# Experts one step later, first f16 weight halves rounded by ScalarE, and separate orders for even and odd steps

**Trace summary.** One profiled execution on the slowest core, in us unless ns is written; L12 is line 12 of the kernel. 1 busy time (PEld: TensorE's weight loads), 2 busy tenths in 40 slices (PEclk: granted clock), 3 DMA queues, 4 the chain that ended last, 5 costly groups with the idle time before them and its releaser, 6 DMA issues.

```text
span 477.4 us, 11873 instructions; the slowest of 8 cores (459.9 to 477.4 us)
## 1 busy us (share of the span) xinstructions
PE 401.6 (84%) x4122; PEld 334.2 (70%) x4122; DVE 361.6 (76%) x859; ACT 349.4 (73%) x744; POOL 303.8 (64%) x300
## 2 busy tenths in 40 slices
PE   0838077999999999998999899989998999888675
PEld 0525064887788788877897789777977797677453
DVE  4455487589968996899789978897889888995413
ACT  1876075688878897889788978897889788985330
POOL 3474455459776977787687868696769676642000
PEclk9966675799999999999999999999999999999755
DMA  8978984145754556555645483558348310000000
GB/s 146 259 127 225 209 292 100 34 158 101 197 120 181 104 168 140 180 110 145 166 154 125 116 206 108 149 112 220 90 137 196 67 37 1 3 1 1 0 1 22
DMA packets 19466, 58.60 MB, mean 123 GB/s; under 512 B 2312, under 2 KB 6864, under 8 KB 17360
## 3 DMA queue, kind: packets, MB, share of 16 engines
q1 hardware_dynamic: 14800, 43.16, 29.9%
q0 software_dynamic: 4608, 14.68, 18.4%
HBM read 72.21 MB, written 0.31 MB: 152 GB/s over the span
## 4 chain that ended last, share of the span: by engine, by line
PE 40%; DVE 27%; ACT 11%; issue 11%; DMA 7%; POOL 2%; SPq 1%; DVEq 0%; ACTq 0%; POOLq 0%
DVE conv L1008 9%; PE z_out_ps L1514 7%; DVE neg_P L1078 6%; PE expert_ps L1296 5%; PE expert_ps L1312 5%; DMA x_other<-in_x 4%; ACT L649 4%; PE z_out_ps L1504 3%; ACT hidden L649 2%; DVE attn_sum L1120 2%; PE z_out_ps L1339 2%; DVE end_decay_scaled L1059 2%; DVE M_A L1051 2%; PE qk_ps L1339 2%; ACT y_squares L770 2%
## 5 line engine op out<-in xcount | busy, mean ns | idle before, releaser
L724 ACT CAST BT_XT<-inv_BT_XT 128x384 f16<-128x384 f32 x160 | 69.1, 488 | 21.9 <-PE inv_BT_XT L1434 12.8
L1078 DVE TENSOR_TENSOR neg_P<-inv_B,level_masks 128x512 f16<-128x512 f32 (+1 forms) x112 | 72.3, 645 | 11.8 <-PE inv_BT_XT L1434 6.1
L496 POOL TENSOR_TENSOR expert_lo<-expert_raw,expert_hi 128x512 f16<-128x512 f32 x64 | 72.6, 1154 | 13.1 <-DMA expert_hi<-in_wffn 8.4
L557 POOL TENSOR_TENSOR y_rms<-y_mean_sq_eps,minus_half 128x4 f32<-128x4 f32 x16 | 20.1, 1257 | 88.7 <-DVE y_mean_sq_eps L1107 88.7
L485 POOL TENSOR_TENSOR w_lo<-w_raw,w_hi 128x512 f16<-128x512 f32 x48 | 54.3, 1158 | 5.5 <-DMA w_raw<-in_wattn 5.5
L1008 DVE SCALAR_TENSOR_TENSOR conv<-qk_ps,conv_w,conv 128x255 f32<-128x255 f32 (+2 forms) x96 | 41.5, 474 | 1.4 <-ACT conv L670 0.8
L1008 DVE SCALAR_TENSOR_TENSOR conv<-v_ps,conv_w,conv 128x255 f32<-128x255 f32 (+2 forms) x96 | 41.6, 475 | 0.4
L649 ACT ACTIVATE hidden<-expert_ps,b 128x256 f32<-128x256 f32 x64 | 30.6, 478 | 14.2 <-PE expert_ps L1296 14.0
L538 POOL TENSOR_TENSOR M_lo<-M_A,M_hi 128x512 f16<-128x512 f32 x16 | 18.4, 1153 | 34.1 <-ACT M_hi L713 34.1
L1514 PE MATMUL z_out_ps<-w_out_scaled,yT 128*128 128x256 f32 x128 | 36.9, 414 | 3.8 <-DVE attn_sum L1120 2.2
L980 DVE TENSOR_TENSOR hidden_lo<-hidden,hidden_hi 128x256 f16<-128x256 f32 x64 | 33.9, 530 | 6.4 <-ACT hidden_hi L652 5.3
(11 more groups left out here) (289 smaller groups left out, 1369.7 us busy)
## 6 DMA issues: line engine op xcount, KB each, us to landing
expert_raw<-in_wffn SPq DMA_DIRECT2D x16, 1024.0 KB, 8.4
w_raw<-in_wattn SPq DMA_DIRECT2D x16, 768.0 KB, 6.1
expert_hi<-in_wffn POOLq DMA_DIRECT2D x16, 512.0 KB, 7.1
w_hi<-in_wattn POOLq DMA_DIRECT2D x16, 384.0 KB, 4.9
decay_rows<-decay_scratch SPq DMA_DIRECT2D x16, 256.0 KB, 4.4
w_out_raw<-in_wattn SPq DMA_DIRECT2D x16, 256.0 KB, 4.3
gin_rows<-gin_scratch SPq DMA_DIRECT2D x16, 128.0 KB, 3.8
x_other<-in_x SPq DMA_DIRECT2D x7, 256.0 KB, 9.3
```

The source lines that it names most:

```text
L496: g.tensor_tensor(el[:, u % ERING, cols], eraw[:, u % ERAW, cols], eh[:, u % ERING, cols], ALU.subtract).then_inc(s_elo, 1)
L724: a.copy(XX[(k + 1) % 2][:, 2 * w:2 * w + 2], b_X[:, 2 * w:2 * w + 2, 0:P + HALF]).then_inc(s_X, 1)
L1078: v.tensor_tensor(nP[:, :, 0:wd], b_B[:, :, 0:wd], nmask[:, k:k + 1, 0:wd].to_broadcast([P, 4, wd]), ALU.mult).then_inc(s_nP, 1)
```

**Old kernel.**

| | before |
|---|---|
| time, median of 3 runs | 479.0 us (477.13 to 479.1) |
| time of the profiled execution | 479.31 us |
| its span on the slowest core (core 3) | 477.4 us |
| spans of the eight cores | 459.9 to 477.4 us |
| mean granted TensorE clock of the cores | 0.918 (core 3) to 0.949 |
| busy on core 3: PE, DVE, ACT, POOL | 401.6, 361.6, 349.4, 303.8 us |

**Task.**

```python
xn = layernorm(x)                                    # x: 8 x 256 x 256
# attention: 16 key heads, 32 value heads of 128, gated delta rule
conv = silu(causal_conv(xn @ W_qkv.T, conv_w))       # 4 taps
q, k, v = split(conv); q, k = l2norm(q), l2norm(k)
beta = sigmoid(xn @ W_b.T); decay = exp(-exp(A_log) * softplus(xn @ W_a.T + dt_bias))
for t in range(T):
    state = state * decay[t]
    delta = (v[t] - k[t] @ state) * beta[t]
    state = state + outer(k[t], delta)
    o[t] = q[t] @ state
y = o * silu(xn @ W_z.T)
s = (y * rsqrt(mean(y * y) + 1e-6) * norm_w) @ W_out.T
# ffn: 8 experts of 1024, top 2, gelu is the exact one
probs = softmax(gelu(xn @ rw1) @ rw2); wgt, idx = top_k(probs, 2)
for e in range(8):
    Ye = gelu(xn @ w1[e] + b1[e]) @ w2[e] + b2[e]
    Ce = gelu(b1[e]) @ w2[e] + b2[e]
    active = any(idx[..., k] == e)                   # over all sequences
    out += active * wgt[..., k:k+1] * where(idx[..., k] == e, Ye, Ce)
x = x + s * silu(out)
```

**Patch.** The experts' work is shifted by one step: hidden chunks in steps 1 to 16, products in steps 3 to 17, bias sums in steps 2 to 16, and the other sequences in the even steps 2 to 14. The high halves of heads 0 and 1 and of the first expert unit are no longer loaded by casting DMAs but rounded by ScalarE from the raw tiles. The load of another sequence is issued before the decay rows of its step instead of at the end. Each of the four computing engines gets one order for even steps and another for odd ones. The arithmetic of every output is unchanged. Of the orders, GpSimd's and TensorE's are shown in full, the others in part.

```diff
--- before.py
+++ after.py
@@ -31,6 +31,8 @@
 W1 = KH * I
 HRAW = 2
 HRING = 3
+EARLY_HEADS = 2
+EARLY_UNITS = 1
 ERAW = 2
 ERING = 4
 EARLY = 4
...
@@ -359,34 +363,40 @@
...
+        def cast_number(n, slots, first):
+
+            return sum(1 for m in range(first, n + 1) if m % slots == n % slots)
+
         def chunk(s, i):
 
-            e, odd = divmod(s, 2)
-            if e >= NE or i >= (IC - EARLY if odd else EARLY):
+            e, late = divmod(s - 1, 2)
+            if e < 0 or e >= NE or i >= (IC - EARLY if late else EARLY):
                 return None
-            return IC * e + EARLY * odd + i
+            return IC * e + EARLY * late + i
 
         def product_of(s):
 
-            e, odd = divmod(s - 2, 2)
-            return e if odd == 0 and 0 <= e < NE else None
+            e, late = divmod(s - 3, 2)
+            return e if late == 0 and 0 <= e < NE else None
 
         def bias_of(s):
 
-            e, odd = divmod(s - 1, 2)
-            return e if odd == 0 and 0 <= e < NE else None
+            e, late = divmod(s - 2, 2)
+            return e if late == 0 and 0 <= e < NE else None
 
         def pair_of(s):
 
-            p, even = divmod(s + 1, 2)
-            return p if even == 0 and 0 < p < NPAIR else None
+            p, odd = divmod(s, 2)
+            return p if odd == 0 and 0 < p < NPAIR else None
 
         def split_unit(s):
 
             return s if s < 2 * NE else None
 
-        def drive(step):
+        def drive(even_step, odd_step):
             for s in range(STEPS):
+                step = odd_step if s % 2 else even_step
+
                 def at_lag(lag, stage, *args):
                     if 0 <= s - lag < NJ:
                         j = s - lag
@@ -438,6 +448,7 @@
                     sp.dma_start(A["dscr"], dcut[0:NV, :]).then_inc(s_dst, 16)
                     sp.dma_start(A["gscr"], gb[0:NV, P:2 * P]).then_inc(s_dst, 16)
                     sp.wait_ge(s_dst, 32)
+                load_pair(s)
                 at_lag(0, load_rows)
                 if s == 0:
...
                     load_expert(s + 1)
-                load_pair(s)
-
-            drive(step)
+
+            drive(step, step)
...
@@ -459,13 +469,13 @@
             g = nc.gpsimd
 
             def cast_head(h):
-                if h < NHK:
+                if EARLY_HEADS <= h < NHK:
                     for s in (s_raw[0], s_raw[1], s_z):
                         before(pool, s, h - HRING + 1)
                     g.dma_start(wh[:, h % HRING], A["wattn"][h][:, 0:FW]).then_inc(s_whd[h % HRING], 16)
 
             def cast_expert(u):
-                if u < 2 * NE:
+                if EARLY_UNITS <= u < 2 * NE:
                     if u >= ERING:
                         e = (u - ERING) // 2
                         if u % 2 == 0:
@@ -478,9 +488,11 @@
             def head_lo(h, part):
                 if h >= NHK:
                     return
-                if part == 0:
+                if h < EARLY_HEADS:
+                    pool.wait_ge(s_hr, HPARTS * h + part + 1)
+                elif part == 0:
                     pool.wait_ge(s_wld[h % HRAW], 16 * (h // HRAW + 1))
-                    pool.wait_ge(s_whd[h % HRING], 16 * (h // HRING + 1))
+                    pool.wait_ge(s_whd[h % HRING], 16 * cast_number(h, HRING, EARLY_HEADS))
                 cols = slice(part * PART, (part + 1) * PART)
                 g.tensor_tensor(wl[:, h % HRING, cols], wraw[:, h % HRAW, cols], wh[:, h % HRING, cols],
                                 ALU.subtract).then_inc(s_wlo, 1)
...
+                if u < EARLY_UNITS:
+                    pool.wait_ge(s_er, PARTS * u + part + 1)
+                elif part == 0:
                     pool.wait_ge(s_eld[u % ERAW], 16 * (u // ERAW + 1))
...
@@ -559,7 +573,6 @@
             g.memset(epst[:], 1e-5).then_inc(s_cst, 1)
             g.memset(mhalf[:], -0.5).then_inc(s_cst, 1)
             pool.wait_ge(s_cst, 2)
-            cast_head(0)
             rstd_of(slice(0, NT), 0)
             g.memset(phalf[:], 0.5).then_inc(s_cst, 1)
             g.memset(ones[:], 1.0).then_inc(s_cst, 1)
@@ -570,30 +583,47 @@
             pool.wait_ge(s_cst, 8)
             for part in range(HPARTS):
                 head_lo(0, part)
-            cast_head(1)
...
-            def step(s, at_lag):
+
+            def even_step(s, at_lag):
+                cast_expert(s + 1)
+                pair_rstd(s)
                 cast_head(s + 2)
-                cast_expert(s + 1)
+                at_lag(1, A_lo)
+                at_lag(1, cross_lo)
+                head_lo(s + 1, 0)
+                head_lo(s + 1, 1)
+                head_lo(s + 1, 2)
+                at_lag(0, qk_lo)
                 at_lag(1, w_out)
                 expert_lo(s, 0)
                 expert_lo(s, 1)
-                pair_rstd(s)
+                at_lag(2, rms)
                 at_lag(1, M_lo)
+                at_lag(0, E_strict)
                 expert_lo(s, 2)
                 expert_lo(s, 3)
+                at_lag(0, k_norm)
+
+            def odd_step(s, at_lag):
+                cast_head(s + 2)
                 head_lo(s + 1, 0)
+                at_lag(1, M_lo)
+                at_lag(1, A_lo)
+                at_lag(1, cross_lo)
+                expert_lo(s, 0)
+                expert_lo(s, 1)
+                expert_lo(s, 2)
                 head_lo(s + 1, 1)
                 head_lo(s + 1, 2)
-                at_lag(1, A_lo)
-                at_lag(1, cross_lo)
+                expert_lo(s, 3)
+                cast_expert(s + 1)
                 at_lag(0, qk_lo)
                 at_lag(2, rms)
                 at_lag(0, E_strict)
                 at_lag(0, k_norm)
-
-            drive(step)
+                at_lag(1, w_out)
+
+            drive(even_step, odd_step)
...
@@ -604,6 +634,20 @@
                 before(act, s_h1, p)
                 src, dst = (tiles(b_qk), xh) if p == 0 else (tiles(b_e), xoh)
                 a.copy(dst[:].rearrange("p k (t c) -> p t k c", t=NT), src).then_inc(s_xh, 1)
+
+            def early_head(h):
+                if h < EARLY_HEADS:
+                    act.wait_ge(s_wld[h % HRAW], 16 * (h // HRAW + 1))
+                    for part in range(HPARTS):
+                        cols = slice(part * PART, (part + 1) * PART)
+                        a.copy(wh[:, h % HRING, cols], wraw[:, h % HRAW, cols]).then_inc(s_hr, 1)
+
+            def early_expert(u):
+                if u < EARLY_UNITS:
+                    act.wait_ge(s_eld[u % ERAW], 16 * (u // ERAW + 1))
+                    for part in range(PARTS):
+                        cols = slice(part * PART, (part + 1) * PART)
+                        a.copy(eh[:, u % ERING, cols], eraw[:, u % ERAW, cols]).then_inc(s_er, 1)
 
             def router_hidden(p):
                 ready(act, s_h1, p)
@@ -636,6 +680,7 @@
 
             def gelu_b1(s, i):
                 if s == 0 and i == 0:
+                    act.wait_ge(s_c2, 64)
                     a.activation(gb1[:], b1[:], ACT.Gelu).then_inc(s_gb, 1)
                     act.wait_ge(s_gb, 1)
                     a.copy(gb1s[:, :, 0], gb1[:]).then_inc(s_gb, 1)
@@ -776,54 +821,87 @@
                     ready(act, s_bTp, 0)
                     a.copy(biasr[:], b_v[0:NE, 0:H]).then_inc(s_bT, 1)
 
+            early_head(0)
...
-            def step(s, at_lag):
-                route(s)
-                at_lag(2, D_hi, 0)
+            def even_step(s, at_lag):
+                gelu_b1(s, 0)
                 if s == 0:
                     decays_b()
+                at_lag(2, D_hi, 0)
                 at_lag(1, A_hi)
+                at_lag(0, silu_z)
+                at_lag(2, D_lo, 0)
+                at_lag(0, newest, 0)
+                at_lag(1, M_hi)
+                early_head(s + 1)
+                at_lag(1, cross_hi)
+                at_lag(2, right_side, 1)
+                at_lag(1, grow, 0)
+                at_lag(0, newest, 1)
+                at_lag(2, D_hi, 1)
+                at_lag(1, grow, 1)
+                at_lag(0, silu, 0)
+                at_lag(0, squares)
+                at_lag(1, grow, 2)
+                at_lag(0, qk_hi)
+                at_lag(2, D_lo, 1)
+                at_lag(1, grow, 3)
+                at_lag(0, silu, 1)
+                hidden(s, 0)
+                at_lag(2, y_square)
+                early_expert(s)
+                hidden(s, 1)
...
+            def odd_step(s, at_lag):
+                route(s)
+                at_lag(1, A_hi)
+                at_lag(2, D_hi, 0)
...
-            def step(s, at_lag):
-                route_part(s, 0)
+            def even_step(s, at_lag):
                 at_lag(1, matrix_MA)
                 pair_stats(s)
-                route_part(s, 1)
                 at_lag(1, end_decay)
                 at_lag(2, residual, 0)
...
+            def odd_step(s, at_lag):
+                route_part(s, 0)
+                at_lag(1, matrix_MA)
+                route_part(s, 1)
+                at_lag(1, mask, 0)
```

(215 more changed lines are left out.)

7 lines of the change are left out of this document (3 added, 4 removed).

**Effect.** Faster: a run takes 5.0% less time than it did.

The kernel after takes 453.2 us (median of 4, 452.24 to 453.69) against 478.1 us of the kernel before (476.32 to 479.1): a ratio of 0.950, 95% interval 0.946 to 0.955. The profiled execution took 453.29 us, its span is 451.1 us on core 0, and the eight cores now lie between 447.7 and 451.1 us, where they lay between 459.9 and 477.4 us. The experiments were run in two other sessions, each beside the kernel before (477.6 us in that of experiments 1 to 4, 479.7 us in that of 5 and 6); the kernel after was not run in them.

What follows compares the result with a forecast made beforehand. It took DMA queues as the limit at the start, TensorE and short chains between engines from 105 to 420 us. Terms -10 - 4 - 4 + 2 + 4 = -12 us took 479 to 467 us, range 456 to 478.

Steps and rivals of the forecast that it cites:

- the wait for the first other sequence: Step 1: VectorE's 9.8 us standstill for that load goes as the sequence moves to step 2, about -10 us.
- shift and orders together: Start, middle and end: -4 us in step 0, -4 us in step 1, nothing in the middle, +4 us at the end.
- the rounding: Start: ScalarE must have the first raw head and round it before it touches x, +2 us.
- the expert's high half and the chunks that leave step 0: Step 0: three casting loads, GpSimd's mostly hidden 8.4 us wait and the expert chunks go, -4 us.
- loses routing and biases: Step 1, the stretch from 58 to 90 us: routing and biases leave it, -4 us.
- the prediction's four terms for the start: Start: -10 us for the wait, -4 us in step 0, -4 us in step 1, +2 us for ScalarE's rounding.
- the last product: End: it moves from step 16 to step 17, and step 16 gets four hidden chunks instead, net +4 us.
- The cost of the orders in the middle: Between 105 and 420 us: the same work only in other orders, no gain and no loss.
- The prediction's strongest rival: 1 us wait in each of some 15 middle steps, last product unhidden at +10 us: 488 us; chance of slower 0.09.

Runs made afterwards that it cites:

- experiments 1 to 4: The kernel before with the other sequence's load first, 467.3 us; shift alone, 462.1; shift and rounding, old order, 472.9; the kernel after with casting loads back, 457.9.
- 5 and 6: Shift and rounding in the old orders with GpSimd's two new lists, 460.7 us; the kernel after with separate orders in steps 0 and 1 only, 457.1 us.

**Why the prediction was wrong in size.**

The direction was right. The predicted 467 us (456 to 478) was 14 us too high: 453.2 us was measured, 24.9 us less than before instead of 12.

**The main cause of the gain is the start, and of that the wait for the first other sequence is the largest part.** With nothing changed but the place of that load in SyncE's list, the kernel before took 467.3 us instead of 478.1, so 10.8 of the 24.9 us. The shift of the experts and of the other sequences, with that load, took 462.1 us; the separate orders on top of it 457.9 us; and ScalarE's rounding on top of both 453.2 us. By these medians the last three parts are worth 5.2, 4.2 and 4.7 us in this order (the intervals of neighbours overlap), but the last two are not independent: rounding without the new orders took 472.9 us. The prediction had -10 us for the wait, -4 for shift and orders together (-4 and -4 at the start, +4 at the end, nothing in the middle) and +2 for the rounding; measured were -10.8, -9.4 and -4.7.

**The wait itself was sized right.** The prediction counted -10 us for it, from VectorE's 9.8 us of idleness; the run with the load moved measured -10.8, by its interval -7 to -15.

**The first term with the wrong sign is the rounding.** The prediction took +2 us for it, as ScalarE would have to round the first head before it touches x. In the kernel after, with casting loads put back in its place, the time rose from 453.2 to 457.9 us, so the rounding was worth -4.7. The M_A of head 0 (the matrix with which a head's levels begin, here the start of step 1) comes 1.9 us earlier with the rounding than with the casting loads (37.9 against 39.9 us, rounded medians of the cores), and not 2 us later. Part of what the prediction hoped from the casting loads' going stood in another term, -4 us for the expert's high half and the chunks that leave step 0; the shift alone, with the casting loads kept, brought the M_A of head 0 from 43.2 to 39.2 us, so that term was right without them.

**Step 1 was read wrongly, and its gain was larger.** The prediction took -4 us since step 1 "loses routing and biases". The core's own routing stays in step 1 in both kernels; what leaves are the biases and the other sequence. With the load moved alone, the stretch from the M_A of head 0 to that of head 1 took 24.4 to 32.4 us over the cores, in the kernel after 22.4 to 24.1, so 6 us less by the medians (29.5 to 23.5) and 9 on the slowest core (32.1 to 23.2). With the shift alone it was 22.6 to 27.5 us on six cores, but 34.4 and 35.2 us on two, on which a small VectorE instruction was held for 10 us; the separate orders removed that. In all, from the start to the M_A of head 1, the slowest core saved 24.6 us (85.7 to 61.1), where the prediction's four terms for the start make 16.

**The clock stands in no term of the prediction.** From the M_A of head 0 to that of head 1 the granted clock averaged 0.66 before (1.0 is 2.4 GHz, 0.5 is 1.2) and TensorE was busy 24.3 us; after, it was 0.94 and 15.2 us, and an estimate from these rows puts some 7 of the 9 us down to the clock. That is busy time and not time of the kernel, and the idle 10 us did not cause it: with the wait taken away alone the clock was still 0.71 and TensorE busy 24.0 us, as the end of step 1 ran at 0.50 there too (medians of the cores for the busy time: 21.7 us before, 22.1 with the load moved). The clock rose only with the rest of the change, and how much time that gave was not tried. Around the idle stretch itself the clock was 0.50 from 52 to 64 us, while TensorE did nothing until 58 us. The Trainium skill, "TensorE: Matmul & The Clock Gate", section "What's actually happening", says that the low clock is the default and activity releases it; the trace agrees, with 0.50 in the later part of the idle stretch and 1.00 from 66 to 70 us, after TensorE had been busy again.

**A step of the prediction failed in its sign: the end.** It said that the last product would cost +4 us net, as TensorE was busy 16.45 of 22 us there. From the M_A of head 15 to the end the slowest core saved 7.5 us (45.3 to 37.9), and if the 2.2 us lost over heads 13 to 15 are counted against it, 5.3. By the medians of the cores, the way from the M_A of head 13 to the end took 90.2 us before, 90.9 with the shift alone, 87.5 with the separate orders too and 86.9 in the kernel after: the shift alone cost 0.7 us there, and the separate orders gained 3.4. With two lists for GpSimd alone it was 90.3 us, so the gain at the end is that of the other engines' lists. Step 16 without the product is 4.1 us shorter to the outputs of head 14 (14.4 to 10.3 us). From there to the end, with the product, it is 27.6 us instead of 30.9 on the slowest core, at a clock of 0.84 where it was 0.56. Over all cores this last stretch took 26.0 to 31.6 us at 0.54 to 0.74 before, and 25.6 to 27.6 us at 0.84 to 0.93 after. So the product runs where TensorE had waited, and most of what is gained is gained on the cores that had the lowest clock. How much of it is the clock alone was not tried.

**The cost of the orders in the middle was forecast as nothing and was 3.6 us** from head 1 to head 13 (295.1 to 298.7 us on the slowest core). With the old order and the shift it was 293.1 to 294.1 us on the cores. GpSimd's two lists bring it: given alone to the kernel with the shift and the rounding, they took the middle from between 293.1 and 293.8 us to between 295.4 and 299.8. The prediction's strongest rival had such a cost, 1 us in each of 15 steps, and was four times too large.

**Why the rounding pays only with the new orders** was not foreseen; the prediction spoke only of ScalarE's side of it. With the old list GpSimd stood 18.3 us for the rounded expert unit while the next head's low halves stood behind it in the list, and a small VectorE instruction was then held for 11 us. The two were not tried apart. With GpSimd's two new lists alone the same kernel went from 472.9 to 460.7 us, and the M_A of head 1 from 77.6 to 82.2 us on the cores to 62.2 to 63.5.

**The cores also came together.** Before, the M_A of head 1 lay between 72.9 and 85.7 us over the eight cores, after between 60.1 and 62.0. The slowest core is the metric: the median span fell from 468.7 to about 449.5 us, 19 us, and the time by 25, so some 6 us of the gain is that the slowest core is no longer far from the others.

**What to carry to other kernels.**

A load that stands last in a queue can hold an engine with a fixed order for its whole queueing time; look for the first wait on it, and try its place in the queue before anything larger. An early wait of different length on each core spreads the cores (here 72.9 to 85.7 us at head 1), and the slowest counts. A lower granted clock beside an idle stretch is not yet its consequence: here, taking the idle stretch away gave its own 10 us and left the clock nearly as it was. When a producer moves to another engine, look at what stands behind its consumer in the consumer's list: the same rounding was worth -4.7 us with one set of lists and +10.8 us with another.

**What the runs showed of the hardware that I had not expected.**

A VectorE tensor_tensor of 128x16 elements with both inputs in SBUF, 0.17 us elsewhere, read as 10.02 us on two cores with the shift alone and as 11.05 to 11.07 us on all eight with the rounding and the old order. Each time it ended as GpSimd's unbroken run ended, eight or nine instructions later (58.00 against 57.96 us), not with the GpSimd instruction that was under way when it began. With GpSimd's new lists, which pause early, it was held 1.55 us, and with all the new orders 1.7 us at most. An instruction that reads PSUM ran at its usual length beside GpSimd: in the kernel before neg_P<-inv_B took 0.68 us at 58.73 us, while GpSimd was busy from 57.65 to 59.91.

The Trainium skill, "SBUF — State Buffer", section "Who interferes with whom", says that a VectorE instruction with two SBUF inputs contends with a GpSimd instruction that reads SBUF. The trace agrees: the held instruction has two SBUF inputs, and GpSimd was reading SBUF. The same page of the Trainium skill says, in "SBUF: two separate sides", that whichever starts first has the shared ports for its whole instruction and the other blocks. Here the block lasted through a whole run of GpSimd instructions, 11.07 us, and not through one, and the measurement decides. Why VectorE did not get in between two of them is open, for in the kernel before it did: a like instruction, begun while GpSimd was busy, ended after 0.91 us, at the end of one GpSimd instruction and with the next following at once. Core 3:

```profile
56.54 1.15 POOL L538 TENSOR_TENSOR M_lo<-M_A,M_hi 128x512 f16<-128x512 f32 x1
57.65 2.26 POOL L496 TENSOR_TENSOR expert_lo<-expert_raw,expert_hi 128x512 f16<-128x512 f32 x2
...
56.81 0.91 DVE L924 TENSOR_TENSOR own_first<-own_first,own_reduced 128x16 f32<-128x16 f32 x1
```
